# Products with V as pairs of 64-row matmuls, projections in runs of four, and two score buffers

## What was changed

The product of a quarter and a head is split by keys: keys 0 to 63 and 64 to 127 become two matmuls in the two 64-row tiles that the scores use, each adding up in a PSUM bank of its own. VectorE copies one half to SBUF, adds the other, and divides there; the banks are free after the addition. The last products behind attention stay in the whole array and in one bank. Score buffers go from three to two; the two banks become the second bank for projections and the second for products. The plan handles one tile a step: after its scores it places products and runs of four projection units (in the whole array) until the time at which it expects the next score buffer to be free. The products may lag by 24 quarters and not 16. The gated network uses the two buffers as it used two of the three.

```diff
-STEP = 2
-LAG = 16
-PROJECTED = 7
+LAG = 24
+RUN, GOAL = 4, 3
+PROJECTED = 14
...
-    SCORES, PRODUCTS, CHANGE, EXP, MASK, EVICT, DIVIDE, STATS, NORM = 1, 0.28, 0.5, 4.72, 1.5, 3.5, 3.2, 3.6, 4
+    SCORES, PRODUCTS, CHANGE, EXP, SEEN, MASK, EVICT, SUM = 1.04, 0.29, 0.9, 4.25, 1.2, 1.5, 0.35, 3.6
+    DIVIDE, STATS, NORM, SLACK = 2.6, 3.6, 4, 0
...
         for g in range(self.steps):
-            here = range(STEP * g, min(STEP * g + STEP, n))
-            begin = max(clock, exp_end.get(STEP * g - 3, 0))
...
-            queue = list(shares.get(g, ()))
-            while queue or ready and (clock < begin + STEP * self.EXP or len(ready) > LAG):
...
+            clock = max(clock, exp_end.get(g - 2, 0)) + self.SCORES
+            act = max(act, clock + self.LINK) + self.EXP
+            exp_end[g] = act + self.SEEN
+            self.pe.append(('S', g))
+            self.act.append(('X', g))
...
+            if g:
+                ready += self.tiles[g - 1]
+            goal += flow[g]
+            free = exp_end.get(g - 1, 0)
...
+                if may_p and (len(ready) > LAG or border and clock < free):
+                    do = 'P'
+                elif may_u and (must or goal >= GOAL and clock < free - self.SLACK):
+                    do = 'U'
+                elif may_p and clock < free:
+                    do = 'P'
+                elif may_u and clock < free - 3 and goal > 0:
+                    do = 'U'
...
+                    long = min(RUN, size - part)
+                    self.pe.append(('U', (no, part, part + long)))
+                    clock += long + (self.CHANGE if self.pe[-2][0] != 'U' else 0)
+                    part += long
+                    goal -= long
...
-    ps_s = [es.enter_context(nc.psum_tensor(f'ps_s{i}', [128, 2, 512], F32)) for i in range(3)]
-    ps_u = es.enter_context(nc.psum_tensor('ps_u', [128, 512], F32))
...
+    ps_s = [es.enter_context(nc.psum_tensor(f'ps_s{i}', [128, 2, 512], F32)) for i in range(2)]
+    ps_u = es.enter_context(nc.psum_tensor('ps_u', [128, 2, 512], F32))
+    ps_o = es.enter_context(nc.psum_tensor('ps_o', [128, 2, 512], F32))
...
             def scores(m):
                 nonlocal seen_exp, seen_ev
-                if m - 2 > seen_exp:
-                    seen_exp = m - 2
-                    pe.wait_ge(sem_exp, m - 2)
...
+                if m - 1 > seen_exp:
+                    seen_exp = m - 1
+                    pe.wait_ge(sem_exp, m - 1)
...
                 for k in range(2):
...
+                    left = PT[:, m % NSLOT, k, c:c + 128]
+                    right = V2[:, (p // 2) % 2, kc, 2 * (p % 2) + k, :]
+                    if full:
+                        inst = pe.matmul(o_half[0][:, qt, k, :], left, right, start=False,
+                                         stop=plan.diagonal(h), skip_group_check=True)
+                    else:
+                        for tile in range(2):
+                            rows = slice(64 * tile, 64 * tile + 64)
+                            inst = pe.matmul(o_half[tile][:, qt, k, :], left[rows], right[rows],
+                                             start=(kc == 0 and qt == 0 and k == 0), stop=plan.diagonal(h),
+                                             skip_group_check=True, tile_position=(64 * tile, 0))
...
+                dve.tensor_copy(o_sum[:, 0:n], o_half[0][:, 0:n]).then_inc(sem_half, 1)
+                dve.wait_ge(sem_half, b + 1)
+                dve.tensor_add(o_sum[:, 0:n], o_half[1][:, 0:n], o_sum[:, 0:n]).then_inc(sem_sum, 1)
+                dve.wait_ge(sem_sum, b + 1)
+                dve.reciprocal(rec[:, b % 2, 0:n], o_sum[:, 0:n, :, 64]).then_inc(sem_rec, 1)
```

More of the change, by code:

```diff
@@ L43, in __init__ @@
         self.xblocks = [(k, min(512, self.keys - k)) for k in range(0, self.keys, 512)]
+        self.vblocks = [range(c, min(c + 2, self.chunks)) for c in range(0, self.chunks, 2)]
         self.blocks = []
@@ L114, in __init__ @@
         self.pv_count = {h: i + 1 for i, h in enumerate(ends)}
-        self.steps = -(-len(self.tiles) // STEP)
+        self.steps = len(self.tiles)
         self.masked = {}
@@ L130, in __init__ @@
                 self.for_products.setdefault(h, []).append(u)
-                self.need[u] = h // (4 * STEP) + 1
+                self.need[u] = h // 4 + 1
         self.units = []
@@ L136, in __init__ @@
         self.before = []
-        self.last_in = [None] * 5
+        self.last_in = [None] * 4
         self.pe = []
@@ L159, in __init__ @@
         for i, u in enumerate(first):
-            self._unit(*u, bank=i % 3)
+            self._unit(*u, bank=i % 4)
         self.nfirst = len(first)
@@ L167, in size @@
         if u[0] == 'K':
-            return self.role.xblocks[u[2]][1] // 64
+            return self.k_block(u)[1] // 64
         if u[0] == 'Q':
@@ L173, in size, with k_block @@
         return dict(W=8, Y=24, T=2)[u[0]]
+    def k_block(self, u):
+        return self.role.xblocks[u[2]]
     def q_rows(self, u):
@@ L179, in v_chunks @@
     def v_chunks(self, u):
-        return range(2 * u[2], min(2 * u[2] + 2, self.role.chunks))
+        return self.role.vblocks[u[2]]
     def diagonal(self, h):
@@ L205, in _attention @@
         n, nb = len(self.tiles), len(self.role.blocks)
-        shares = self._shares()
+        units, flow = self._shares()
+        goal, unit, part, bank, bank_free = 0, None, 0, 0, [0, 0]
         norms = {}
@@ L211, in _attention @@
         later = []
-        bank_free = o_free = 0
+        o_free = 0
         ready = []
@@ L239, in _attention @@
         for g in range(self.steps):
-            here = range(STEP * g, min(STEP * g + STEP, n))
-            begin = max(clock, exp_end.get(STEP * g - 3, 0))
[L242 to L251, removed]
+            clock = max(clock, exp_end.get(g - 2, 0)) + self.SCORES
[3 more added lines that the diff above has]
+            self.act.append(('X', g))
+            if g in self.masked:
+                later.append((exp_end[g], self.MASK * sum(self.diagonal(h) for h in self.tiles[g]), ('M', g)))
+            for qt in norms.get(g - 2, ()):
                 self.act.append(('R', qt))
                 later.append((act + 4, self.NORM, ('N', qt)))
-            clock += self.CHANGE
-            for m in range(max(STEP * g - STEP, 0), STEP * g):
-                ready += self.tiles[m]
-            queue = list(shares.get(g, ()))
-            while queue or ready and (clock < begin + STEP * self.EXP or len(ready) > LAG):
-                on_dve(clock, 0, None)
-                may_u = queue and (queue[0][1] > 0 or clock >= bank_free)
+            if g:
+                ready += self.tiles[g - 1]
+            goal += flow[g]
+            free = exp_end.get(g - 1, 0)
+            while True:
+                on_dve(clock, 0, None)
+                if unit is None:
+                    at = next((i for i, x in enumerate(units) if x[0] <= g and not
+                               (x[2][0] == 'W' and x[2][1] >= 2 and ('N', x[2][1] - 2) not in self.dve)), None)
+                    if at is not None:
+                        unit, part = units.pop(at)[1:], 0
+                must = unit is not None and unit[0] <= g
+                may_u = unit is not None and (part > 0 or clock >= bank_free[1 - bank])
                 p_time = 0
@@ L268, in _attention @@
                 border = any(self._first(h) for h in ready[1:])
[L269 to L278, removed]
+                if may_p and (len(ready) > LAG or border and clock < free):
[6 more added lines that the diff above has]
+                    do = 'U'
+                elif must or len(ready) > LAG + 8:
+                    clock = min(([max(clock + 0.1, bank_free[1 - bank])] if unit else []) +
+                                ([max(clock + 0.1, p_time)] if ready else []))
+                    continue
+                else:
+                    break
@@ L279, in _attention @@
+                if do == 'U':
+                    u = unit[1]
+                    if part == 0:
+                        bank = 1 - bank
+                        self._new(*u, bank=bank)
+                        done = self.quarters[ready[0]] if ready else self.quarters[4 * g]
                         assert u[0] != 'V' or done[0] >= 2 * u[1] - 2, u
                         assert u[0] != 'W' or ('P', self.block_end[nb * 7 + u[1] // 2]) in self.pe, u
-                    no = self.unit_no[u]
@@ L286, in _attention @@
+                    part += long
+                    goal -= long
+                    if part == size:
+                        unit = None
+                        bank_free[bank] = on_dve(clock + self.LINK, 0.3 + self.EVICT * size, ('E', no))
                         if u[0] == 'W':
@@ L294, in _attention @@
                     if block is not None:
-                        o_free = on_dve(clock + self.LINK, self.DIVIDE, ('D', block))
-            clock += self.CHANGE
-        self.late_p = ready + [h for m in here for h in self.tiles[m]]
```

(160 more changed lines are left out.)

23 lines of the change are left out of this document (10 added, 13 removed).

## The program it belongs to

```python
Q, K, V = (einsum('bse,hed->bhsd', x, W) + b for W, b in ((Wq, bq), (Wk, bk), (Wv, bv)))
scores = where(causal, einsum('bhsd,bhtd->bhst', Q, K) / 8, -inf)
o = einsum('bhst,bhtd->bhsd', softmax(scores), V)          # heads joined to 1024
x = layernorm(x + o @ Wo + bo)
wg, wu, wd = (w.astype(float32) / 127 for w in (w_gate, w_up, w_down))
x = layernorm(x + (silu(x @ wg.T) * (x @ wu.T)) @ wd.T)
```

## Where the time went without the edit

| | |
|---|---|
| time, median of 3 | 1155.98 us (1155.47 to 1156.21) |
| span of the profiled execution, slowest core | 1154.1 us (cores 1152.7 to 1154.1) |
| TensorE matmul busy | 1132.3 us, 98% |
| ScalarE busy | 619.9 us, 54% |
| VectorE busy | 366.5 us, 32% |
| granted TensorE clock, mean of the cores | 0.997 to 0.999 of full speed |

### Profiler output for the unedited kernel

How to read it: one execution, slowest core, us unless ns; L and a number is a source line. 1 busy time by engine, 2 the same in 40 slices (tenths; PEclk the granted TensorE clock), 3 DMA queues, 4 the chain that set the end, 5 groups by cost and what they waited for, 6 DMA issues and landing times.

```text
span 1154.1 us, 29150 instructions; the slowest of 8 cores (1152.7 to 1154.1 us)
## 1 busy us (share of the span) xinstructions
PE 1132.3 (98%) x11882; PEld 675.7 (59%) x11882; DVE 366.5 (32%) x712; ACT 619.9 (54%) x723; POOL 96.7 (8%) x172
## 2 busy tenths in 40 slices
PE   8999999999999999999999999999999999999997
PEld 4667767767677667777666544444444455555443
DVE  1342232322323223232345664212223332121233
ACT  0039999989999999999999644111110021111100
POOL 4000000000000000001040101111100011110000
PEclk9999999999999999999999999999999999999999
DMA  9952100211000110052578668445420145453011
GB/s 131 160 103 43 25 13 7 40 16 25 12 7 13 25 20 18 7 86 77 118 192 176 127 120 156 73 77 82 80 55 37 55 91 88 82 87 56 19 55 58
DMA packets 51050, 78.33 MB, mean 68 GB/s; under 512 B 20896, under 2 KB 29216, under 8 KB 50016
## 3 DMA queue, kind: packets, MB, share of 16 engines
q0 software_dynamic: 30480, 64.37, 31.5%
q1 hardware_dynamic: 20288, 11.75, 3.7%
q10 hardware_dynamic: 144, 0.26, 0.1%
HBM read 112.80 MB, written 7.86 MB: 105 GB/s over the span
## 4 chain that ended last, share of the span: by engine, by line
PE 94%; DMA 3%; DVE 1%; issue 1%; POOL 1%; ACT 0%; POOLq 0%; DVEq 0%; ACTq 0%
PE ps_s L907 13%; PE ps_s L901 13%; PE bank_o L879 13%; PE ps_s L847 12%; PE ps_s L820 9%; PE ps_u L755 9%; PE ps_u L776 8%; PE ps_u L820 4%; PE ps_u L766 4%; PE ps_u L797 3%; DMA x<-x 3%; PE ps_s L797 1%; PE ps_s L776 1%; PE ps_s L755 1%; ACT PT L947 0%
## 5 line engine op out<-in xcount | busy, mean ns | idle before, releaser
L947 ACT ACTIVATE PT<-ps_s 128x1024 bf16<-128x1024 f32 x546 | 524.2, 1023 | 44.8 <-PE ps_s L847 36.8
L879 PEld LDWEIGHTS bank_o<-V,PT 128*128 128x128 bf16 x4368 | 167.6, 97 | 52.9 <-issue 23.0
L879 PE MATMUL bank_o<-V,PT 128*128 128x65 bf16 x4368 | 190.2, 193 | 1.1 <-issue 0.9
L966 ACT ACTIVATE gs<-ps_s 128x512 bf16<-128x512 f32 (+1 forms) x96 | 54.8, 571 | 225.1 <-PE ps_s L901 225.0
L907 PE MATMUL ps_s<-x1T,wub 128*128 128x512 bf16 (+1 forms) x768 | 171.2, 366 | 0.0
L901 PE MATMUL ps_s<-x1T,wgb 128*128 128x512 bf16 (+1 forms) x768 | 171.2, 366 | 0.0
L847 PE MATMUL ps_s<-Q2T,K2T 64*128 64x256 bf16 (+1 forms) x2964 | 168.8, 243 | 2.0 <-ACT PT L947 1.8
L1083 DVE TENSOR_TENSOR hT<-ps_s,gs 128x512 bf16<-128x512 f32 (+1 forms) x96 | 63.2, 658 | 232.6 <-PE ps_s L907 218.1
L847 PEld LDWEIGHTS ps_s<-Q2T,K2T 64*128 64x128 bf16 x2964 | 98.1, 94 | 43.9 <-issue 29.2
L907 PEld LDWEIGHTS ps_s<-x1T,wub 128*128 128x128 bf16 x768 | 75.1, 98 | 80.4
L755 PE MATMUL ps_u<-x,wk_sb 128*128 128x512 bf16 x464 | 117.4, 380 | 3.7 <-DMA x<-x 3.0
(11 more groups left out here) (66 smaller groups left out, 616.4 us busy)
## 6 DMA issues: line engine op xcount, KB each, us to landing
wgb<-wg POOLq DMA_DIRECT2D x48, 256.0 KB, 4.2
wub<-wu POOLq DMA_DIRECT2D x48, 256.0 KB, 4.9
xq_sb<-bo POOLq DMA_DIRECT2D x15, 512.0 KB, 6.4
xq_sb<-xq POOLq DMA_DIRECT2D x15, 512.0 KB, 13.4
x<-x POOLq DMA_DIRECT2D x7, 1024.0 KB, 39.8
y<-y SPq DMA_DIRECT2D x14, 512.0 KB, 2.7
wd_sb<-wd POOLq DMA_DIRECT2D x6, 1024.0 KB, 11.7
wk_sb<-wk POOLq DMA_DIRECT2D x8, 256.0 KB, 4.5
```

The source lines that it names most:

```text
L879: inst = pe.matmul(ps_o[:, qt, k, :], PT[:, m % NSLOT, k, c:c + 128], V2[:, (p // 2) % 2, kc, 2 * (p % 2) + k, :], start=(kc == 0 and qt = ...
L947: act.activation(PT[:, no % NSLOT], ps_s[no % 3][:], AF.Exp, scale=SCALE).then_inc(sem_exp, 1)
L966: act.activation(gs[:, no % 2, 0:n], ps_s[1 + no % 2][:, 0, 0:n], AF.Silu, scale=1.0 / 127.0).then_inc(sem_silu, 1)
```

## Timing with the edit

The kernel now needs 4.0% more time.

The changed kernel took 1202.9 us (median of 4, 1200.4 to 1206.0) against 1156.0 us: 1.0405 times as long, 95% interval 1.0384 to 1.0427. The forecast was 1147 us.

The account below looks back on a forecast made before the run. It took TensorE to set the step in attention, with ScalarE nearly full and at most 36.8 us to win. The sum was 1156 - 12 (finer order) + 3 (second score buffer) = 1147 us, range 1120 to 1190 us.

Parts of the forecast that it names:

- twice the instructions at no price: Attention products: twice as many matmuls, charged only if halves do not run side by side; otherwise no term in the sum.
- the gain of 12 us from the finer order: Attention: single score tiles between products, two projection banks and better-placed runs win a third of the 36.8 us score wait.
- Its own count: Attention: two changes in each of 273 steps before; some 250 projection runs need two each, so nearly as many remain.
- The cost of a change, 0.11 us: TensorE in attention: switching between row tiles and whole array costs about 0.11 us, some 60 us over 273 steps.
- The second score buffer: Attention with two score buffers: a late score tile now stops ScalarE, as a 0.86 us run nearly matches an exponential; 3 us charged.
- The strongest way to the slower side: Attention products: halves not side by side cost 31 ns each, 4368 more add some 135 us, ending near 1280 us.
- partial overlap: Attention products: if the two halves overlap only partly, the time ends between the forecast and near 1280 us.

## Looking back

### Why the prediction was wrong

**The main cause.** The change makes the kernel 47 us slower (1156.0 to 1202.9 us), and 33 us of it come from the number of TensorE's instructions. Splitting every product into two 64-row matmuls adds some 4,300 matmuls and as many weight loads in attention, in the time in which TensorE works hardest. It then stands still for pieces of its program that come late: 23 to 32 us a core in stops of over 0.5 us where there were 1 to 6, put down to "issue" in the profile, and 134 of 156 such stops end 1.2 to 1.7 us after a piece of program has landed. Next to the longer ones the granted clock is 0.50 for 14 to 21 us a core in all; eight V matmuls took 1.82 us in such a stretch and 0.98 outside, so by an estimate 6 to 9 us are lost there. With one pair of 64x150 matmuls in place of two pairs of 64x65, nearly the same streaming in half the instructions (it leaves out the second head's weights) and all else as changed, the kernel took 1170.0 us, and the stops were gone (1 to 4 us).

**Why the pieces come late.** The program comes in pieces of 16 KB through DMA, 107 of them in the 619 us of attention on one core, 5.8 us apart, where it was 74 in 572 us, 7.7 us apart. In one place no piece started for 12 us while transfers moved 101 GB/s, and the products stood still 3.11 us until one had landed. With the large loads of attention cut away the time was 1175.7 and 1178.8 us with the program unchanged. So most of the delay needs both the faster use and the transfers. A few stops came without transfers, one of 3.4 us behind a stretch at 2 GB/s; why those pieces were late stays open. The Trainium skill, in "Runtime: NRT & Kernel Launch" (Instruction fetch mechanics), says that instructions are fetched in blocks of 16 KiB by the sequencer's own DMA queue and that the cost of crossing a block is mostly hidden. The block is as the trace has it (133 packets, 2.18 MB); "mostly hidden" held for the kernel before and not for this one.

**The step that failed first: twice the instructions at no price.** The prediction gave the added matmuls a price only in case that the two halves of a product did not run side by side. For halves that do, it put the added instructions at nothing and gave no reason. The halves did run side by side, and the added instructions cost 33 us all the same.

**The step that failed second: the gain of 12 us from the finer order.** The prediction took a third of the 36.8 us that the exponentials had waited for scores, and had no row that freed time on TensorE, the engine that by its own reading sets the step. Its own count said that nearly as many changes between row tiles and whole array remain, and that was right (544 before, 572 after, on the same core). Where TensorE is full and its work stays, a better order cannot shorten the wait. Freed of the stops by half the product instructions, the new order lost 14 us (1170.0 against 1156.2 us), and the exponentials waited 43.6 us. Some 3 us of this are the 28 added changes, and some 5 us are no loss of the order: they belong to the 64x150 matmuls of that kernel, which took 65 ns a quarter and not 63. The rest was not tested by itself and stays open. A part of it in the changed kernel are the seams between products and scores in the row tiles, which need no change now: by the ends of the matmuls on one core, a pair of score matmuls ended 66 ns after products and 60 ns after other scores at 128 columns, 129 and 110 ns at 256, some 3 us in 239 places.

**The cost of a change, 0.11 us, was right.** A score matmul of 128 columns ended 0.106 us later behind a projection than behind other scores. With products in the whole array in the new order, 436 more changes lengthened attention by 45.9 us on one core, 0.105 us each, which leaves next to nothing for the single-tile order and the two score buffers in that kernel. The Trainium skill, in "TensorEngine Tiling (Array Packing)" (Key Properties), says that a change of the tiling mode drains the engine; the trace agrees in that each change costs time, those 0.106 us, and does not show a drain as such. That kernel took 1201 us, about the 1202.9 us of the full change: the row tiles save some 30 us of changes in this order, and their instructions cost that much again.

**The second score buffer: 3 us were charged.** TensorE's own waits for the exponentials went from 1.8 to 3.7 us in total, which speaks for a price no higher; no run measured it by itself.

**The strongest way to the slower side was the wrong one.** The prediction feared that the two halves of a product would not run side by side (near 1280 us). They do. In the chain of waits after the change (start, duration, line) 56 half products follow each other in 0.87 us:

```profile
291.39 0.87 PE ps_o L896 x56
```

That is 31 ns a pair, just what one whole-array product took before. The range, up to 1190 us, held only partial overlap as a cause of loss; the supply of instructions was no term of the sum, though the page of the kernel before has a line for the queue that brings them (100 pieces).

### What to carry to other kernels

A split that keeps the array's time can still double the instructions: count them, and look how often a piece of the program must come (packets of the instruction queue over the stretch) and what else the DMA engines carry there. Where TensorE shows idle time put down to "issue" in the middle of a row of equal matmuls, compare its end with the landings of those pieces. And a wait on an engine that does not set the step is not time to be won: first find what the engine that sets it would no longer have to do.

### What the runs showed of the hardware that was not expected

TensorE ran through 107 pieces of program in attention without much harm as long as large loads were away (6 to 12 us of stops), and through 74 with the loads (1 to 6 us); with both it lost 23 to 32 us. Of the stops of over 0.5 us, 134 of 156 ended 1.2 to 1.7 us after a piece had landed. At one stop of 3.44 us the granted clock fell to 0.50 and stayed there for 6.8 us; at another of 3.31 us it stayed at 1.00. In the two row tiles, pairs of 64-row matmuls of 65 columns ended 31 ns apart, a matmul every 16 ns. A change between row tiles and whole array put the end of the next matmul off by 0.106 us.
